# Layer 1 attention: probabilities turned by transposing DMAs instead of TensorE

## The edit

GpSimd's scaling now writes the float16 high part `ph` (with the factor 2^15 folded into the reciprocal, a second small VectorE operation), and VectorE makes the low part `pl` from the exponentials in SBUF. Two transposing DMAs per pair, issued by SyncE, turn `ph` into `pth` and `pl` into `ptl`, and the value products read those. The transposes on TensorE, ScalarE's copy out of PSUM and the bank bookkeeping go away. Scores run four pairs ahead (`AHEAD` 3 to 4), splits two. `pexp`, `pth` and `ptl` have two slots for two pairs each, `ph` and `pl` one. SyncE follows the common list of steps too, so weight loads and transposes share one order. A score tile of 640 columns is cut as 384 + 256 instead of 512 + 256 (128 of them unused). A semaphore of the norms is merged with another.

```diff
-AHEAD = 3
+AHEAD, SPLIT_AHEAD = 4, 2
...
-            plong, pshort = sbl("plong", [P, 2, 2, S]), sbl("pshort", [P, 2, 2, BLK])
-            ptnh, ptnl = sbl("ptnh", [P, PT_RING, BLK], F16), sbl("ptnl", [P, PT_RING, BLK], F16)
+            pexp = sbl("pexp", [P, 2, 2 * TILES * P])
+            ph, pl = sbl("ph", [P, 2 * TILES * P], F16), sbl("pl", [P, 2 * TILES * P], F16)
+            pth, ptl = sbl("pth", [P, 2, 2 * TILES * P], F16), sbl("ptl", [P, 2, 2 * TILES * P], F16)
...
+def place(j):
+    t, pair = PAIRS[j][0], j % 2
+    first = PAIRS[j - 1][0] + 1 if pair else 0
+    return 2 * P * first, 2 * P * (first + t + 1)
+
+def overlapped(j, ring):
+    lo, hi = place(j)
+    before = range(max(0, j - 2 * ring - 1), j - 2 * ring + 2)
+    return [i for i in before if i < j and i // 2 == j // 2 - ring and place(i)[0] < hi and lo < place(i)[1]]
...
 def group_steps(more):
-    turns = [("turn", u) for u in range(NUNIT)]
...
+        if j + SPLIT_AHEAD < NPAIR:
+            side.insert(0, ("split", j + SPLIT_AHEAD))
...
 def change(outs=()):
+    splits = [("splitnext", j) for j in range(SPLIT_AHEAD)]
+    return [("vturn", 0), *nxt[0:2], *outs[0], *nxt[2:4], *outs[1], nxt[4], splits[0], *nxt[5:8], splits[1]]
...
+            def load_behind(k, g):      # SyncE
+                sp.wait_ge(w_split, g * CHUNKS + (k + 1))
+                if k + RAW_RING < CHUNKS:
+                    load(k + RAW_RING, g, k)
...
+            def turn_pair(j, g):        # SyncE
+                before = overlapped(j, 2)
+                if before:
+                    sp.wait_ge(av_unit, g * NUNIT + (LAST_UNIT[before[-1]] + 2))
+                sp.wait_ge(ph_ready, g * NHEADS + (2 * j + 2))
+                sp.dma_start_transpose(turned(pth, j).rearrange("p (c q) -> p c q", q=P), ph[:, pair(j)]).then_inc(p_turns(j), 16)
+                sp.wait_ge(pl_ready, g * NHEADS + (2 * j + 2))
+                sp.dma_start_transpose(turned(ptl, j).rearrange("p (c q) -> p c q", q=P), pl[:, pair(j)]).then_inc(p_turns(j), 16)
...
-            def turn(u, g):             # TensorE
-                pe.wait_ge(p_ready, g * NPAIR + (j + 1))
-                        last = nc.tensor.transpose(ps[:, b, (2 * (kk - k) + i) * P:(2 * (kk - k) + i + 1) * P],
-                                                   pbuf(2 * j + i)[:, kk * P:(kk + 1) * P], identf[:])
...
             def av(u, g):               # TensorE
+                    pe.wait_ge(p_turns(j), g * (32 * (NPAIR // 4)) + 32 * (j // 4 + 1))
-                    last = products(pe, ps[:, 6 + j % 2, 0:2 * P], (vh[:, kk, :], vl[:, kk, :]),
-                                    (ptnh[:, u % PT_RING, c:c + 2 * P], ptnl[:, u % PT_RING, c:c + 2 * P]), kk == 0, kk == t)
+                    last = products(pe, ps[:, 6 + j % 2, 0:2 * P].rearrange("p (i q) -> p i q", i=2), (vh[:, kk, :], vl[:, kk, :]),
+                                    (high[:, kk, :, :], low[:, kk, :, :]), kk == 0, kk == t)
...
-                    nc.scalar.activation(ptnh[:, i % PT_RING, 0:w], ps[:, b, 0:w], ACT.Copy, scale=float(1 << P_SHIFT)).then_inc(high_ready, 1)
...
-                    nc.vector.scalar_tensor_tensor(out=ptnl[:, i % PT_RING, 0:w], in0=ps[:, b, 0:w], scalar=float(1 << P_SHIFT),
-                                                   in1=ptnh[:, i % PT_RING, 0:w], op0=ALU.mult, op1=ALU.subtract).then_inc(low_ready, 1)
+                elif kind in ("split", "splitnext"):
+                    for n in (2 * i, 2 * i + 1):
+                        dve.wait_ge(ph_ready, gg * NHEADS + (n + 1))
+                        nc.vector.scalar_tensor_tensor(out=pl[:, head(n)], in0=pbuf(n), scalar=rinv[:, n:n + 1], in1=ph[:, head(n)],
+                                                       op0=ALU.mult, op1=ALU.subtract).then_inc(pl_ready, 1)
...
                     nc.vector.reciprocal(rinv[:, n - 1:n + 1], rowsum[:, n - 1:n + 1]).then_inc(rinv_ready, 1)
+                    dve.wait_ge(rinv_ready, gg * NHEADS + n)
+                    nc.vector.tensor_scalar(rinv[:, n - 1:n + 1], rinv[:, n - 1:n + 1], float(1 << P_SHIFT), None, ALU.mult).then_inc(rinv_ready, 1)
...
-                    pool.wait_ge(rinv_ready, gg * NPAIR + (n // 2 + 1))
+                    for j in overlapped(n // 2, 1):
+                        pool.wait_ge(p_turns(j), gg * (32 * (NPAIR // 4)) + 32 * (j // 4 + 1))
+                    pool.wait_ge(rinv_ready, gg * NHEADS + (n + 1))
-                    nc.gpsimd.tensor_scalar(pbuf(n - 1), pbuf(n - 1), rinv[:, n - 1:n], 1.0, ALU.mult, ALU.mult)
+                    nc.gpsimd.tensor_scalar(ph[:, head(n - 1)], pbuf(n - 1), rinv[:, n - 1:n], 1.0, ALU.mult, ALU.mult).then_inc(ph_ready, 1)
```

More of the change, by code:

```diff
@@ L119, in __init__ @@
         self.step = sem("norm_step")
-        self.veps_ready, self.sd_ready = sem("veps_ready"), sem("sd_ready")
+        self.sd_ready = sem("sd_ready")
         self.xn_ready, self.turned = sem("xn_ready"), sem("turned")
@@ L140, in vector @@
         dve.wait_ge(self.step, n)
-        nc.vector.tensor_scalar(self.veps[:], self.mv[:, :, 1], EPS, None, ALU.add).then_inc(self.veps_ready, 1)
+        n = step.inc(nc.vector.tensor_scalar(self.veps[:], self.mv[:, :, 1], EPS, None, ALU.add))
         meanwhile()
@@ L169, in tensor, with scalar_sqrt @@
             last.then_inc(self.turned, 1)
-    def scalar_sqrt(self, nc, act):
-        act.wait_ge(self.veps_ready, 1)
+    def scalar_sqrt(self, nc, act, stats):
+        act.wait_ge(self.step, (2 * ST if stats else ST) + 1)
         nc.scalar.activation(self.sd[:], self.veps[:], ACT.Sqrt).then_inc(self.sd_ready, 1)
@@ L283, in layer0 @@
         att_turned, att_high, att_low = sem("att_turned"), sem("att_high"), sem("att_low")
-        o_ps, y_ps, xb_ready, t_ready, x1_ready = (sem(n) for n in ("o_ps", "y_ps", "xb_ready", "t_ready", "x1_ready"))
+        o_ps, y_ps, xb_ready, x1_ready = (sem(n) for n in ("o_ps", "y_ps", "xb_ready", "x1_ready"))
         any_turned, any_step, flag_ready = sem("any_turned"), sem("any_step"), sem("flag_ready")
@@ L652, in _ @@
             nc.scalar.activation(wkh[:, :, AUX:P], wkv[:, :, HD0:2 * HD0], ACT.Copy).then_inc(wk_high, 1)
-            norm.scalar_sqrt(nc, act)
+            norm.scalar_sqrt(nc, act, True)
             act.wait_ge(wq_in, 16)
@@ L1002, in _ @@
                 dve.wait_ge(o_ps, t + 1)
-                nc.vector.tensor_tensor(xn[:, t, :], ps[:, 2 + t % 2, :], resid[:, t, :], ALU.add).then_inc(t_ready, 1)
-                dve.wait_ge(t_ready, t + 1)
+                nc.vector.tensor_tensor(xn[:, t, :], ps[:, 2 + t % 2, :], resid[:, t, :], ALU.add).then_inc(norm_step, 1)
+                dve.wait_ge(norm_step, HG0 * ST + t + 1)
                 dve.wait_ge(y_ps, t + 1)
@@ L1105 @@
 UNITS = [(j, k) for j, (t, _) in enumerate(PAIRS) for k in range(0, t + 1, 2)]
-PT_RING, W_RING, RAW_RING = 4, 3, 2
-AHEAD = 3
+W_RING, RAW_RING = 3, 2
+TILES = ST + 1
+AHEAD, SPLIT_AHEAD = 4, 2
 NPAIR, NUNIT, NHEADS = len(PAIRS), len(UNITS), 2 * len(PAIRS)
@@ L1124, in group_steps @@
         main[j].append(("av", u))
-        if u + 2 < NUNIT:
-            main[j].append(turns[u + 2])
-    out = [("wo", i) for i in range(G1)] + turns[:2]
+    out = [("wo", i) for i in range(G1)]
     for j in range(NPAIR):
@@ L1151, in change @@
     nxt = [("qknext", n) for n in range(CARRIED)]
-    if outs:
-        return [nxt[0], outs[0], *nxt[1:3], outs[1], *nxt[3:]]
-    return nxt
+    splits = [("splitnext", j) for j in range(SPLIT_AHEAD)]
+    outs = [[o] for o in outs] or [[], []]
+    return [("vturn", 0), *nxt[0:2], *outs[0], *nxt[2:4], *outs[1], nxt[4], splits[0], *nxt[5:8], splits[1]]
 def first_steps():
@@ L1164, in first_steps @@
     return out + change()
-BANK_KINDS = ("turn", "out")
 FIRST_TILE = [n for n in range(NHEADS) if PAIRS[n // 2][0] == 0]
[L1173 to L1181, removed]
+LAST_UNIT = {j: u for u, (j, _) in enumerate(UNITS)}
+def place(j):
[6 more added lines that the diff above has]
+    return [i for i in before if i < j and i // 2 == j // 2 - ring and place(i)[0] < hi and lo < place(i)[1]]
 def layer1(nc, a, keep):
@@ L1207, in layer1 @@
         woh, wol = sb("woh1", [P, G1, D], F32R), sb("wol1", [P, G1, D], F32R)
-        raw = sb("raw", [P, RAW_RING, BLK])
+        raw = keep["raw"][:, 4:4 + RAW_RING, :]
         cos, sin = (keep["raw"][:, 2 * i:2 * i + 2, :].rearrange("p b c -> p (b c)") for i in range(2))
@@ L1230, in layer1 @@
         rotated_ready, rot_step, kq_ready = sem("rotated_ready"), sem("rot_step"), sem("kq_ready")
-        qk_filled, max_step, max_ready, exp_ready, rinv_ready, p_ready = (
-            sem(n) for n in ("qk_filled", "max_step", "max_ready", "exp_ready", "rinv_ready", "p_ready"))
-        bank_filled, high_ready, low_ready, av_unit = sem("bank_filled"), sem("bk_high"), sem("bk_low"), sem("av_unit")
+        qk_filled, max_step, max_ready, exp_ready, rinv_ready = (
+            sem(n) for n in ("qk_filled", "max_step", "max_ready", "exp_ready", "rinv_ready"))
```

(135 more changed lines are left out.)

9 lines of the change are left out of this document (removed).

## The program it belongs to

```python
q = (xn @ wq.T)...; k = (xn @ wk.T)...; v = (xn @ wv.T)...   # 32, 8, 8 heads
q = q * cos + rotate_half(q) * sin                           # k too; each k, v serves 4 q heads
scores = einsum('bhqd,bhkd->bhqk', q, k) / sqrt(128)
scores = scores * key_scale_for_late_rows + causal
probs  = softmax(scores, axis=-1)
attn   = einsum('bhqk,bhkd->bhqd', probs, v)
x      = x + attn @ wo.T + gated_ffn(xn)
```

## The kernel as it stood

| | |
|---|---|
| median of 3 runs | 1749.36 us (1746.89 to 1749.46) |
| profiled execution | 1756.22 us, span 1754.4 us |
| TensorE busy | 1619.1 us (92%) |
| TensorE weight loads busy | 1218.9 us (69%) |
| VectorE busy | 1130.4 us (64%) |
| ScalarE busy | 707.1 us (40%) |
| GpSimd busy | 818.0 us (47%) |
| DMA queue 1, share of 16 engines | 11.8% |
| TensorE busy in each 100 us from 500 to 1500 us | 93.33 to 98.48 us |
| first and last start of the value transpose, one per group | 470.4 and 1424.8 us |

### One profiled run, no edit

The page is one execution under the profiler, slowest core; times in us unless marked ns, Lnnn a source line. Parts: engine busy times, 40 slices in busy tenths (PEclk is TensorE's granted clock), DMA queues, the critical chain, the costliest instruction groups (busy, mean ns, idle before and its releaser), DMA issues. The chain is left out here.

```text
span 1754.4 us, 32014 instructions
## 1 busy us (share of the span) xinstructions
PE 1619.1 (92%) x10895; PEld 1218.9 (69%) x10895; DVE 1130.4 (64%) x1963; ACT 707.1 (40%) x1467; POOL 818.0 (47%) x808
## 2 busy tenths in 40 slices
PE   6788999997889989989989989989989999989999
PEld 4444444466768778778778778778868777767887
DVE  7877788225856766766766676676686686644333
ACT  4445556751145145235235325325425415532221
POOL 4088999300643553453363464354265264234331
PEclk9999999998989999999999999999999999989999
DMA  6440000001100100010010011011011012012101
GB/s 129 55 68 3 2 2 2 2 14 45 44 25 19 31 26 19 19 37 19 13 43 19 13 31 31 3 30 43 1 31 37 7 30 55 1 49 67 42 14 49
DMA packets 52952, 51.26 MB, mean 29 GB/s; under 512 B 28653, under 2 KB 35021, under 8 KB 52797
## 3 DMA queue, kind: packets, MB, share of 16 engines
q1 hardware_dynamic: 52818, 49.30, 11.8%
HBM read 37.56 MB, written 2.10 MB: 23 GB/s over the span
## 5 line engine op out<-in xcount | busy, mean ns | idle before, releaser
L1487 ACT ACTIVATE ptnh<-ps 128x512 f16<-128x512 f32 (+1 forms) x320 | 176.4, 554 | 286.1 <-PE ps L1419 285.5
L1599 DVE SCALAR_TENSOR_TENSOR ptnl<-ps,ptnh 128x512 f16<-128x512 f32 (+1 forms) x320 | 203.0, 636 | 131.2 <-ACT ptnh L1487 129.8
L72 PE MATMUL ps<-xth,wh 128*128 128x512 f32 (+1 forms) x552 | 223.1, 404 | 7.4 <-DVE rot L1566 3.6
L74 PE MATMUL ps<-xth,wl 128*128 128x512 f32 (+1 forms) x552 | 217.2, 394 | 0.0
L73 PE MATMUL ps<-xtl,wh 128*128 128x512 f32 (+1 forms) x552 | 216.7, 393 | 0.0
L1588 DVE TENSOR_REDUCE negm<-ps 128x1 f32<-128x768 f32 (+3 forms) x224 | 183.3, 818 | 24.9 <-PE ps L1399 23.5
L72 PE MATMUL ps<-ptnh,vh 128*128 128x256 f16 x576 | 162.9, 283 | 20.2 <-DVE ptnl L1599 18.9
L1509 ACT ACTIVATE plong<-ps,negm 128x1024 f32<-128x1024 f32 (+3 forms) x128 | 121.9, 952 | 143.7 <-DVE negm L1588 143.7
L1686 POOL TENSOR_SCALAR pshort<-pshort,rinv 128x128 f32<-128x128 f32 (+3 forms) x64 | 34.1, 533 | 282.0 <-DVE rinv L1621 282.0
L73 PE MATMUL ps<-ptnl,vh 128*128 128x256 f16 x576 | 161.6, 281 | 0.0
L74 PE MATMUL ps<-ptnh,vl 128*128 128x256 f16 x576 | 161.5, 280 | 0.0
(11 more groups left out here) (236 smaller groups left out, 3797.0 us busy)
## 6 DMA issues: line engine op xcount, KB each, us to landing
raw<-in_w SPq DMA_DIRECT2D x48, 256.0 KB, 2.6
raw<-in_wo SPq DMA_DIRECT2D x32, 256.0 KB, 2.6
qstack<-qpart SPq DMA_DIRECT2D x40, 128.0 KB, 5.2
raw<-in_gate_main SPq DMA_DIRECT2D x10, 256.0 KB, 2.8
raw<-in_up_main SPq DMA_DIRECT2D x10, 256.0 KB, 3.0
raw<-in_down_main SPq DMA_DIRECT2D x10, 256.0 KB, 2.7
resid<-in_x SPq DMA_DIRECT2D x4, 512.0 KB, 5.1
out<-resid SPq DMA_DIRECT2D x8, 256.0 KB, 2.0
```

The source lines that it names most:

```text
L72: pe.matmul(out, lh, rh, start=first, stop=False)
L74: return pe.matmul(out, ll, rh, start=False, stop=last)
L1487: nc.scalar.activation(ptnh[:, i % PT_RING, 0:w], ps[:, b, 0:w], ACT.Copy, scale=float(1 << P_SHIFT)).then_inc(high_ready, 1)
L1599: nc.vector.scalar_tensor_tensor(out=ptnl[:, i % PT_RING, 0:w], in0=ps[:, b, 0:w], scalar=float(1 << P_SHIFT), in1=ptnh[:, i % PT_RING, 0: ...
```

## A guess before measuring

The prediction took layer 1 to be bounded by TensorE. From 1749 us it took 104 for transposes, 15 for waits and 5 for re-cut scores, and added 35 of new idle time: 1660 us, range 1610 to 1725.

## Measured

The kernel now needs 8.6% more time.

The kernel with the change takes 1898.24 us (median of 4 runs, 1897.08 to 1900.13) against 1748.59 us beside it: ratio 1.0858, 95% interval 1.0839 to 1.0877. It is 150 us slower, where 1660 us was forecast. The profiled execution took 1897.79 us, its span is 1896.0 us.

A forecast was written before the change was run, and what follows sets the result against it.

The forecast's parts named there:

- What TensorE no longer does: TensorE, layer 1's eight groups: 1,152 transposes leave at 0.09 us each, 104 us off the path.
- the charge for new idle time: Long pairs' chain through GpSimd, VectorE and the low transpose: 4 to 5 us new idle per group, 35 us in all.
- the 15 us credited for waits that go: TensorE idled 20.2 us ahead of the value products, waiting for the low part made from PSUM; 15 us credited.
- the prediction's sum: Whole kernel: 1749 - 104 - 15 - 5 + 35 = 1660 us; the 5 is for tile 4's re-cut scores.
- the ring of the single buffers: Long pairs, one buffer per part: GpSimd, VectorE, low transpose, GpSimd again, 7 to 8 us against 6 to 7 of TensorE work.
- the in-order queue that waits for weights at the start of a group: Issuing queue: in order, also waits for weights at group start; within the 4 to 5 us idle charged per group.
- VectorE's load: VectorE's low part: 203.0 us from PSUM, same columns from SBUF, load hardly moves apart from a small extra multiply per pair.
- The strongest way to the other side: Eight long pairs' ring links in series behind busy in-order queues: 140 us per group, about 1785 us; slower given 0.13.

## Review

### Why the prediction was wrong

**Main cause.** The transposing DMAs and the weight loads are issued by SyncE in one order, and the loads wait until GpSimd has split an earlier chunk. So finished probabilities stood behind loads that were not allowed to go yet, and TensorE idled for them, 12 us in one place of every group. With seven of each group's loads put behind the transposes, and nothing else changed, the kernel took 1797.0 us instead of 1898.2: 101 of the 150 us lost. The single slot of the high part is the second cause: two slots alone gave 1857.1 us, 41 less, and both edits 1772.5 us, 126 less (the two overlap, so they do not add up to 142).

**What TensorE no longer does was sized about rightly.** The prediction took 104 us off for 1,152 transposes at 0.09 us each, from the distance of starts. Before, the time less its attention waits of 0.5 us and more is 1749 - 39 = 1710 us. For the change it is 1898 - 258 = 1640 us, with both edits 1772 - 160 = 1612 us, and with both edits and no split 1724 - 119 = 1605 us: 70, 98 and 105 us less, at mean granted clocks of 0.913, 0.947 and 0.957 (0.975 before). So most of the 104 us shows in the runs, the more of it the higher the clock; an exact match is not shown. It was spent on waiting.

**The step that failed** is the charge for new idle time, 4 to 5 us per group, 35 us in all. The waits rose from 39 to 258 us, by 219 us or 27 us per group; so the 15 us credited for waits that go was not there either. With 219 us in place of both, the prediction's sum gives 1749 - 104 - 5 + 219 = 1859 us. The other 39 us have no run of their own; the lower clock is the likely part. The prediction named both mechanisms, the ring of the single buffers and the in-order queue that waits for weights at the start of a group, but put the second into half a sentence. Followed through the list of steps it had a size: four load steps stand ahead of pair 2's transposes, each waits for a GpSimd split, and in the trace of before the four splits of a group took 9.1 us, from the start of the first row here to the end of the second (642.69 + 1.29 - 634.92):

```profile
634.92 0.62 POOL L1632 TENSOR_SCALAR woh<-raw 128x512 fp32r<-128x512 f32 x1
...
642.69 1.29 POOL L1634 TENSOR_TENSOR wol<-raw,woh 128x512 fp32r<-128x512 f32 x1
```

**TensorE was also slower right after the long waits.** After the wait of 12.1 us the value products start 0.21 us apart (681.20 and 681.41), from 685 on 0.11 us apart (685.25 and 685.36). The granted clock of the two stretches (start and end; length, TensorE's busy time; clock, DMA share, GB/s) is 0.50 and 1.00, the lower and the higher of the two levels, 1.2 and 2.4 GHz:

```profile
680.60:683.30 2.70, 2.70 (x13) 0.50 0.12 24
683.40:690.00 6.60, 5.72 (x40) 1.00 0.80 149
```

The kernel's mean granted clock fell from 0.975 to 0.913. The prediction had no term for it.

**VectorE's load was not unchanged.** The prediction let the split cost as much from SBUF as from PSUM. It took 239.1 us instead of 203.0, and in one piece of 2.5 to 3.4 us per long pair, in order ahead of the row maxima that free the score banks, where the old low parts were pieces of 0.6 us. Leaving the split out, with the low part then missing from the output, took the kernel with both edits from 1772.5 to 1724.1 us. That is the split's worth together with what it costs GpSimd and the second transpose.

**The strongest way to the other side** was that every link of the ring runs in series, at 1785 us. The direction was right, and it came out 113 us worse, more for the queue's order (101 us) than for the ring (41 us with two slots).

**What stays open.** With both edits 160 us of waits remain, most at the scores. Over 5 us per group of it come at the change of groups, where the kernel before had next to none: TensorE waits 2.3 us for VectorE's rotation of keys and queries and 3.1 us for the exponentials of the first tile's scores.

```profile
624.47 0.80 PE L72 MATMUL ps<-kth,qth 128*128 128x512 f32 x1 [2.28 <-DVE rot L1556]
642.11 0.58 PE L72 MATMUL ps<-k0h,qth 128*128 128x256 f32 x1 [3.10 <-ACT pexp L1526]
```

Both waits stand in every kernel here that has the change and the split; whether the longer lead of the scores (four pairs for three) causes them was not tested. Two new orders failed: the split behind the maxima gave 2041.3 us, where the rows show 7.0 us from split to value products, more than the order left them; the weights' splits moved later gave 1813.0 us, as loads ahead of a pair's transposes then waited for those later splits. Which order or lead would bring the change below the kernel before was not found. A queue of its own for the loads was not tried.

The Trainium skill, page "VectorE: DVE Perf Modes", section "Rules for kernel authors", says to use TensorE for a 128x128 transpose if PSUM as the destination is acceptable. This case agrees as far as it goes: TensorE's transposes lay 0.09 us apart, a transposing DMA landed after 3.3 us (median), and of the kernels that turn both parts by DMA the fastest took 1772.5 us against 1752.4 us of the kernel before beside it.

### What to carry to other kernels

Work taken off the bounding engine is worth its price only if its replacement arrives in time: for each consumer, write down the chain of issues that precede it on every engine that works through its list in order, with the wait of each, before counting the gain. Do not put transfers that a consumer waits for behind transfers that wait for a free buffer on the same issuing engine. A piece of several us in the list of such an engine delays what stands behind it: here the split in front held up the scores, and behind the maxima it held up the value products. The slots of a buffer go into the same list: here the second slot of the high part was worth 41 us.

### What the runs showed of the hardware

A small GpSimd operation took up to three times as long where VectorE's split ran beside it. GpSimd's groups kept apart by shape, 560 to 1400 us (count, busy us, mean ns), before:

```profile
L1686 POOL TENSOR_SCALAR pshort<-pshort,rinv 128x128 f32<-128x128 f32 x12 | 4.5, 372 | 17.7 <-DVE rinv L1621 17.7
```

after:

```profile
L1694 POOL TENSOR_SCALAR ph<-pexp,rinv 128x128 f16<-128x128 f32 x10 | 12.0, 1199 | 17.9 <-DVE rinv L1627 15.0 <-DMA ptl<-pl 2.9
...
L1694 POOL TENSOR_SCALAR ph<-pexp,rinv 128x384 f16<-128x384 f32 x10 | 9.2, 917 | 11.2 <-DVE rinv L1627 11.1
```

and with the split left out:

```profile
L1698 POOL TENSOR_SCALAR ph<-pexp,rinv 128x384 f16<-128x384 f32 x12 | 7.1, 588 | 2.3 <-DVE rinv L1631 2.3
...
L1698 POOL TENSOR_SCALAR ph<-pexp,rinv 128x128 f16<-128x128 f32 x12 | 4.5, 375 | 18.0 <-DVE rinv L1631 18.0
```

The scaling of a 128x128 tile took 372 ns before, 1199 ns beside the split and 375 ns without it: it is the split, not the float16 output. The long tiles lost little in these groups (128x1024: 1118 ns before, 1170 with the change). The Trainium skill, page "SBUF — State Buffer", section "SBUF: two separate sides", says that GpSimd and a VectorE operation with two SBUF inputs lock a shared port pair against each other for a whole instruction. The traces agree: the old low part read one operand from PSUM, the split reads both tensors from SBUF.
